# Attention and feed-forward layer on one core: batches overlapped at their ends, and the eight value products of a block in one run

### Which function is being tuned?

```python
x = x + attn(layernorm(x))
    q, k, v = x @ Wq + bq, x @ Wk + bk, x @ Wv + bv          # 8 heads of 64, 1024 tokens
    weights = softmax(einsum('bdsh,bdth->bdst', q, k) / sqrt(8))
    feats = einsum('bdst,bdth->bdsh', weights, v)
    attn = feats @ Wo + bo
x = x + ffn(layernorm(x))
    h = silu(x @ Wg.T) * (x @ Wu.T)                           # 1408 wide, weights unpacked from 4 bits
    y = h @ Wd.T;  ffn = y / sqrt(mean(y * y) + 1e-6)
```

### What was edited?

The attention is written as stages: a first, a body (looped twice) and a last. A stage holds the scores of one batch and, among them as filler, what was the tail of the batch before: the values of its last two blocks (block numbers -2 and -1), the output projection, the second normalisation and the transposes. Only the last stage has a tail. The filler is laid out by groups of two units. The eight value products of each head in a block, two halves before, stand in one run in the first group of the block two later, followed by the product that sums the exponentials. Because the values of the next batch are written while the last pair of heads still needs the old ones, v is laid out by pairs and the last pair is copied to a slot of its own by ScalarE. The transposes of x1 move from max_psum into the two-bank ring, x1_parts gets a buffer of its own, and the sums of six blocks of each batch, and now of all eight in the first three, are inverted by way of the small DMA moves. Four of the eight "v" projections of a batch are made before its first scores' group, where it was two.

```diff
@@ -23,15 +23,28 @@
 UNITS = BLOCKS * ST
 CHUNKS = BATCH * SEQ // NC
 CT = NC // P
-EARLY_V = 2
+EARLY_V = 4
 
 STATS_UNITS = tuple(2 + 4 * i for i in range(ST))
 SCALES_UNIT = STATS_UNITS[-1] + 2
 NORM_UNITS = (40, 41, 42, 43, 46, 47, 48, 49)
-XT_UNITS = (44, 45, 46, 47, 50, 52, 53, 54)
-
-QK_UNITS = ((2, 4, 10, 12), (18, 20, 26, 28), (34, 36, 37, 42), (50, 58, 60, 61))
-V_UNITS = (0, 1, 3, 5, 6, 7)
+
+
+
+GROUPS_A = UNITS // 2
+WO_GROUPS = (5, 5, 6, 7, 8, 9, 10, 11)
+SCALE_GROUPS = (6, 6, 7, 8, 9, 10, 11, 12)
+NORM_X1_GROUPS = (7, 7, 8, 9, 10, 11, 12, 13)
+X1T_GROUPS = (8, 9, 9, 10, 11, 12, 13, 14)
+RESIDUAL_GROUPS = (0, 1, 2, 3, 7, 7, 8, 9)
+RESIDUAL_GROUP = 24
+MOVE_GROUP = 12
+
+
+QK_GROUPS = ((1, 2, 6, 7), (10, 13, 14, 15), (17, 18, 19, 21), (25, 27, 29, 30))
+V_GROUPS = (0, 1, 2, 3)
+NEXT_V_GROUPS = (29, 30, 31, 31)
+XT_GROUPS = (22, 22, 23, 23, 25, 25, 26, 26)
 AHEAD = 9
 LATE_DOWN = AHEAD - 3
 
@@ -52,32 +65,39 @@
         self.turns = [len(uses[k::banks]) for k in range(banks)]
 
 
-def attention_schedule(last):
-
-
-    filler = {g: [] for g in range(UNITS)}
+def attention_fillers(has_before, has_next):
+
+
+    filler = {g: [] for g in range(GROUPS_A)}
+    for c in range(-2 if has_before else 0, BLOCKS - 2):
+        filler[4 * (c + 2)] += [("pv", c, 0), ("pv", c, 1), ("sum", c)]
     for i in range(EARLY_V, ST):
-        filler[V_UNITS[i - EARLY_V]].append(("v", i))
-    for c in range(BLOCKS - 2):
-        filler[ST * (c + 2)] += [("pv", c, 1), ("sum", c)]
-    if not last:
+        filler[V_GROUPS[i - EARLY_V]].append(("v", i))
+    if has_before:
         for i in range(ST):
-            filler[XT_UNITS[i]].append(("xt", i))
-    for p in range(PAIRS - 1 if last else PAIRS):
-        for n, g in enumerate(QK_UNITS[p]):
-            filler[g].append(("qk", (p + 1) % PAIRS, n))
-    for c in range(BLOCKS - 1):
-        filler[ST * (c + 1) + ST - 1].append(("pv", c, 0))
-
-    tail = [("pv", BLOCKS - 2, 1), ("sum", BLOCKS - 2), ("spread", BLOCKS - 1)] + [("wo", i) for i in range(4)]
+            filler[WO_GROUPS[i]].append(("wo", i - ST))
+        for i in range(ST):
+            filler[X1T_GROUPS[i]].append(("x1t", i - ST))
+    if has_next:
+        for i in range(ST):
+            filler[XT_GROUPS[i]].append(("xt", ST + i))
+    for p in range(PAIRS if has_next else PAIRS - 1):
+        for n, g in enumerate(QK_GROUPS[p]):
+            filler[g].append(("qk", p + 1, n))
+    if has_next:
+        for i, g in enumerate(NEXT_V_GROUPS):
+            filler[g].append(("v", ST + i))
+    return filler
+
+
+def attention_tail():
+    tail = [("pv", BLOCKS - 2, 0), ("pv", BLOCKS - 2, 1), ("sum", BLOCKS - 2), ("spread", BLOCKS - 1)] + [("wo", i) for i in range(4)]
     tail += [("pv", BLOCKS - 1, 0), ("pv", BLOCKS - 1, 1), ("sum", BLOCKS - 1), ("x1t", 0), ("x1t", 1)]
     for i in range(2, ST):
         if i + 2 < ST:
             tail.append(("wo", i + 2))
-        elif not last:
-            tail.append(("v", i + 2 - ST))
         tail.append(("x1t", i))
-    return filler, tail
+    return tail
 
 
...
+
+    class Stage:
+
+
+        def __init__(self, before, has_next, lead, tail):
+            self.has_before, self.has_next, self.tail = before is not None, has_next, tail
+            self.filler = attention_fillers(self.has_before, has_next)
+            uses = lead + [u for g in range(GROUPS_A) for u in self.filler[g]] + tail
+            self.uses = uses = [u for u in uses if u[0] in IN_RING and u[0::2] != ("pv", 1)]
+            start = before.end if before else 0
+            self.end = (start + len(uses)) % 2
+            self.bank = {u: (start + n) % 2 for n, u in enumerate(uses)}
+            self.turns = [sum(self.bank[u] == k for u in uses) for k in range(2)]
+            self.turn = {u: sum(self.bank[o] == self.bank[u] for o in uses[:n]) for n, u in enumerate(uses)}
+            if before:
+
+                back, own = len(before.uses) - before.uses.index(("qk", PAIRS, 3)), ("qk", 0, 3)
+                self.bank[own], self.turn[own] = (start - back) % 2, -((back + 1) // 2)
+
+            self.order = {u: n for n, u in enumerate(u for u in uses if u[0] != "pv")}
+
+    lead = [("xt", i) for i in range(ST)] + [("qk", 0, n) for n in range(4)] + [("v", i) for i in range(EARLY_V)]
+    first = Stage(None, True, lead, [])
+    body = Stage(first, True, [], [])
+    last = Stage(body, False, [], attention_tail())
+    assert body.end == first.end
...
-        v = sb("v", [P, ST, F])
+
+
+        v = sb("v", [P, PAIRS + 1, ST, P])
         neg_max = sb("neg_max", [P, 2 * CT])
...
+        x1_parts = sb("x1_parts", [P, 2, 2, KT, P], f32r)
...
-        x1_parts = probs[:, 0, ST - 2:].bitcast(f32r).rearrange("p s n (k t) -> p s n k t", k=KT)
...
+        def stages(eng, program):
+            program(Place(first, 0, 0))
+            with eng.Fori(0, BATCH - 2) as loops:
+                program(Place(body, loops + 1, loops))
+            program(Place(last, BATCH - 1, BATCH - 2))
 
...
+            def program(ph):
+                for G in range(GROUPS_A):
+                    c, j = G // 4, G % 4
+                    if c or ph.has_before:
+                        part_sums(ph, c - 1, (1, ) if j == 0 else (2 * j, 2 * j + 1))
+                    if ph.has_before:
+                        for i in range(ST):
+                            if SCALE_GROUPS[i] == G:
+                                scale_of_x1(ph, i - ST)
+                            if RESIDUAL_GROUPS[i] == G:
+                                add_residual(ph, i - ST)
+                    if j == 3 and (c >= 2 or ph.has_before):
+                        scale_feats(ph, c - 2)
+                    if ph.has_next and G == SCALES_UNIT // 2 + 1:
                         for half in range(2):
                             tiles = slice(half * ST // 2, (half + 1) * ST // 2)
-                            pool.wait_ge(var_ready, b + 1)
+                            pool.wait_ge(var_ready, ph.b + 1)
                             nc.gpsimd.tensor_tensor(rstd[:, tiles], var_eps[:, tiles], minus_half[:], ALU.pow
                                                     ).then_inc(rstd_ready, 1)
-                        pool.wait_ge(rstd_ready, b * 2 + 2)
...
+            def move_last_pair(ph):
+
+                if ph.has_before:
+                    act.wait_ge(values_done, ph.b * (2 * BLOCKS) + VALUES)
+                for n in range(2):
+                    use = ("v", ST - 1 - n)
+                    act.wait_ge(emptied[ph.bank(use)], ph.empty(use))
+                nc.scalar.activation(v[:, PAIRS], v[:, PAIRS - 1], ACT.Copy).then_inc(last_pair_moved, 1)
+
+            def normalise_x1(ph, i):
...
+            def high_x1(ph, i):
+                use = ("x1t", i)
+                act.wait_ge(parts_stored[i % 2], ph.b * (32 * ST // 2) + (STORED + 32 * (i // 2)))
+                act.wait_ge(general_done, ph.done(use))
+                nc.scalar.activation(x1_parts[:, i % 2, 0], general_psum[:, ph.bank(use), :].rearrange(
                     "p (k t) -> p k t", k=KT), ACT.Copy).then_inc(x1_high_ready, 1)
 
-            act.sem_inc(raw_done, 2)
...
+            def program(ph):
+                for G in range(GROUPS_A):
+                    c, j = G // 4, G % 4
+                    copy_scores(ph, 2 * G)
+                    copy_scores(ph, 2 * G + 1)
+                    for use in ph.filler[G]:
                         if use[0] == "xt":
-                            copy_out(use, b)
-                    if g >= ST:
-                        for t in (g % ST, g % ST + 1):
-                            exponentials(g // ST - 1, t, b)
-                    for use in uses:
+                            copy_out(ph, use)
+                    if c or ph.has_before:
+                        for t in (2 * j, 2 * j + 1):
+                            exponentials(ph, c - 1, t)
+                    for use in ph.filler[G]:
                         if use[0] == "qk":
-                            copy_out(use, b)
-                        if use[0] == "sum" and use[1] < DIRECT:
-                            copy_values(use[1], b)
-                for use in tail:
+                            copy_out(ph, use)
+                        if use[0] == "sum":
+                            copy_values(ph, use[1])
+                        if use[0] == "x1t":
+                            high_x1(ph, use[1])
+                    if ph.has_before:
+                        for i in range(ST):
+                            if NORM_X1_GROUPS[i] == G:
...
+                if kind == "sum" and direct(ph, use[1]):
                     c = use[1]
                     p, tok = place(c)
...
+            dve.sem_inc(max_done, MAXED)
+            dve.sem_inc(x1_split, SPLIT)
+            dve.sem_inc(x1_shift_ready, SHIFTED)
+
+            def program(ph):
+                for G in range(GROUPS_A):
+                    c, j = G // 4, G % 4
+                    if c or ph.has_before:
```

(232 more changed lines are left out.)

328 lines of the change are left out of this document (156 added, 172 removed).

### What does the profiler show before the change?

The page is one execution under the profiler, slowest core; times in us unless marked ns, Lnnn a source line. Parts: engine busy times, 40 slices in busy tenths (PEclk is TensorE's granted clock), DMA queues, the critical chain, the costliest instruction groups (busy, mean ns, idle before and its releaser), DMA issues. The chain is left out here.

```text
span 1902.6 us, 23210 instructions
## 1 busy us (share of the span) xinstructions
PE 1676.1 (88%) x6342; PEld 861.3 (45%) x6342; DVE 1356.6 (71%) x1659; ACT 1097.6 (58%) x1539; POOL 1141.9 (60%) x704
## 2 busy tenths in 40 slices
PE   2999998799989889999889998757999999999995
PEld 2433343333333333334333333325667667666664
DVE  6268876347786436888445767635998998998996
ACT  2247674136675225767324767425777778777774
POOL 0037665207756504767521767624988988988985
PEclk7999999899999899999989999877999999999996
DMA  8200101310010230110140000137101201202101
GB/s 295 93 17 29 34 23 51 101 56 28 23 40 12 76 119 17 34 34 18 50 133 1 6 12 12 50 106 297 45 24 65 88 17 72 88 17 72 44 14 52
DMA packets 80772, 112.52 MB, mean 59 GB/s; under 512 B 10914, under 2 KB 44202, under 8 KB 79786
## 3 DMA queue, kind: packets, MB, share of 16 engines
q1 hardware_dynamic: 80682, 111.44, 17.7%
HBM read 69.01 MB, written 42.30 MB: 59 GB/s over the span
## 5 line engine op out<-in xcount | busy, mean ns | idle before, releaser
L519 POOL TENSOR_TENSOR part_sum<-part_sum,probs 128x1024 f32<-128x1024 f32 x192 | 453.5, 2362 | 157.4 <-ACT probs L623 147.2
L1403 PE MATMUL ffn_psum<-x_parts,w 128*128 (+1 forms) x1408 | 361.6, 402 | 36.9 <-DMA x_parts<-x_parts_scratch 16.5
L619 ACT ACTIVATE probs<-score_psum 128x1024 f32<-128x1024 f32 x256 | 249.7, 1022 | 224.3 <-PE score_psum L942 213.1
L1224 POOL TENSOR_TENSOR gate_up_sum<-part 128x512 f32<-128x512 f32 x176 | 269.3, 1532 | 98.9 <-DVE part L1344 98.1
L942 PE MATMUL score_psum<-qT,kT 64*128 64x512 f32 x1024 | 275.3, 655 | 46.4 <-DVE run_max L722 35.3
L1403 PEld LDWEIGHTS ffn_psum<-x_parts,w 128*128 128x128 f32 x1408 | 258.7, 189 | 126.3 <-DVE part L1344 25.4
L733 DVE TENSOR_TENSOR probs<-probs,max_psum 128x1024 f32<-128x1024 f32 x256 | 298.2, 1205 | 24.2 <-PE max_psum L962 24.2
L623 ACT ACTIVATE probs<-probs 128x1024 f32<-128x1024 f32 x256 | 260.5, 1058 | 82.2 <-DVE probs L733 79.7
L722 DVE TENSOR_TENSOR run_max<-score_psum,run_max 128x1024 f32<-128x1024 f32 x192 | 234.8, 1223 | 96.7 <-ACT probs L619 91.4
L1344 DVE SCALAR_TENSOR_TENSOR part<-ffn_psum,consts,part 128x512 f32<-128x512 f32 x352 | 248.1, 741 | 54.2 <-PE ffn_psum L1403 28.6
L903 PE MATMUL general_psum<-probs,v 128*64 128x512 f32 x1024 | 241.0, 613 | 18.4 <-ACT probs L623 17.5
(11 more groups left out here) (97 smaller groups left out, 1885.0 us busy)
## 6 DMA issues: line engine op xcount, KB each, us to landing
x_parts_scratch<-probs SPq DMA_DIRECT2D x64, 256.0 KB, 2.8
x_parts<-x_parts_scratch SPq DMA_DIRECT2D x7, 2048.0 KB, 7.9
x_in<-in_L_attn_x_dram SPq DMA_DIRECT2D x48, 256.0 KB, 2.7
ffn_values<-stage SPq DMA_DIRECT2D x33, 256.0 KB, 3.5
w<-ffn_values SPq DMA_DIRECT2D x11, 768.0 KB, 14.4
residual<-in_L_attn_x_dram SPq DMA_DIRECT2D x32, 256.0 KB, 2.8
x_scratch<-x_out SPq DMA_DIRECT2D x32, 256.0 KB, 2.1
residual<-x_scratch SPq DMA_DIRECT2D x8, 1024.0 KB, 5.2
```

Of the source, the lines that this page charges most:

```text
L519: nc.gpsimd.tensor_tensor(part_sum[:], part_sum[:], probs[:, c % 2, t], ALU.add).then_inc(part_sum_step, 1)
L619: nc.scalar.activation(probs[:, c % 2, t], score_psum[:, g % 2], ACT.Copy).then_inc(raw_done, 1)
L1224: nc.gpsimd.tensor_tensor(gate_up_sum[:, s, which, :], part[:, s, 2 * which, :], part[:, s, 2 * which + 1, :], ALU.add).then_inc((gate_sum ...
L1403: last = nc.tensor.matmul(psum[:, bank, :], w[:, i, which * KT + k, :], x_part(ph.chunk_of(use), part, k), start=part == 0, stop=part == 1)
```

### What were the times without the change?

| quantity | value |
| --- | --- |
| median of 3 runs | 1902.78 us (1902.23 to 1904.62) |
| the profiled execution's own time | 1904.44 us |
| span of the profile | 1902.6 us |
| granted TensorE clock, mean | 0.943 |
| PE busy (matmul) | 1676.1 us, 88% |
| DVE (VectorE) busy | 1356.6 us, 71% |
| POOL (GpSimd) busy | 1141.9 us, 60% |
| ACT (ScalarE) busy | 1097.6 us, 58% |

### What was predicted before the run?

TensorE was taken to bound the kernel. Some 87 us at three batch ends, less about 4 us three times kept, left 75; less 9 given back, 66 us off 1902.8 gave 1836 us, range 1808 to 1862.

### Faster or slower?

Change in run time: -2.4%.

| quantity | before | after |
| --- | --- | --- |
| median | 1902.51 us (1901.96 to 1904.62) | 1857.68 us (1857.51 to 1857.97) |
| ratio, 95% interval | | 0.9763 [0.9746, 0.9779] |
| span of the profile | 1902.6 us | 1855.4 us |
| granted TensorE clock, mean | 0.943 | 0.958 |
| PE busy | 1676.1 us | 1652.1 us |

The kernel became 44.8 us faster, where 66 us had been forecast; the time lies inside the range of 1808 to 1862 us. Windows of the kernel after, cut where the scores of a batch begin (first stage, the two turns of the loop, the scores of the last stage, its tail from 1150 us, the feed-forward part); the columns are those of the earlier trace rows.

A forecast was written before the change was run, and what follows sets the result against it.

The forecast's parts named there:

- The overlap: Laying three batch ends among the next batch's scores was to bring 75 us, after what is kept.
- the idle time and slow products of three batch ends: At three batch boundaries, about 26 us each plus 3.46 us of wait for featsT could go: some 87 us.
- the loop's turn: Issue wait where the loop turns, 3.83 us in the trace; forecast to stay, about 4 us three times.
- the idle time at the ends: Each of the first three batch ends wastes about 16 us of TensorE idle time, with 2 us more at the next head.
- the way to the other side: Transposes in the shared two-bank ring wait behind softmax work: 96 us back, ending near 1932 us; chance of slower 0.05.
- The misread period: A whole batch period was taken as 318.20 us, holding 290.30 us of TensorE work.
- The slow products: At each of the first three batch ends, the lower TensorE clock wastes 8 us (0.16 of 50.10).
- What the run of eight gives back: Six or so light blocks in the first and last batch lose 1 to 2 us each, about 9 us.

### Why was the prediction right in direction and off in size?

- **The overlap is the main cause of the gain, but it brought three quarters of what was forecast.** The prediction put the idle time and slow products of three batch ends at 87 us, kept 12 us for the loop's turn, and so had 75 us from laying each end among the next batch's scores. (Its own terms, 26 and 3.46 us at each end, add up to 88 us.) With the overlap alone, the run of eight undone, the kernel took 1843.7 us, 56 us less than before (60 us between the profiles); with the run, the change gained 44.8 us. The two batches in the loop measured 306.8 and 303.0 us before and 281.4 and 282.1 us after, close to the 25 us an end. The third end, shared by the first and the last batch, is where it fell short: the two batches took 608.1 us before, 591.4 us with the overlap alone, and 608.6 us in the changed kernel.
- **The term that missed most is the idle time at the ends, with new waits put at nothing.** Of the 75 us, 51 us were to be idle time of TensorE. With the overlap alone its idle time fell by 37.5 us in the profile (226.5 to 189.0). Most of the old waits at the ends went (for the exponentials from 17.5 to 4.4 us, for featsT, the scaled features ahead of the output projection, from 23.4 to 7.5, for the parts' split from 21.7 to 10.0), but 16.7 us of waits came that the kernel before did not have: a product of the ring waits until VectorE has added an earlier output projection to the residual. The sum had no term for these; the prediction named them only as the way to the other side, at 96 us. So 15 to 19 us of the missing 21 lie here, and 2 to 5 us in the price of the run of eight. That the new waits are the whole of the shortfall was not isolated.
- **The misread period did not matter.** The prediction called a window of 318 us a whole period; a period is 306.8 us, and both hold the same 27.9 us of idle time, which is what the sum used.
- **The slow products came out right in total, partly by luck.** Forecast were 8 us at each of three ends, 24 us. PE's busy time fell by 24.0 us with the same 6342 matmuls (22.9 us with the overlap alone), and the granted clock rose from 0.943 to 0.958; but the two stages in the loop gave 10.9 and 9.7 us of it, and all the rest of the kernel 3.4 us. In the kernel before, eight value products took 1.79 us in a steady run (5.37 us for 24) and 3.68 us behind a wait of 4.38 us. The Trainium skill, TensorE: Matmul & The Clock Gate, "What's actually happening", says that an idle array runs at 1.2 GHz and a busy one at 2.4 GHz; the trace agrees.
- **The loop's turn was counted wrong, in the kernel's favour.** The prediction kept some 12 us for it. It was 9.7 us before, and the trace after shows no such wait: the next batch's first scores stand right behind the maximum's transposes. With the overlap alone it appeared once, with 2.84 us. That the overlap hides the turn is read from the traces, not tried.
- **What the run of eight gives back was right in place and cause, and too small.** It was put at 9 us, as six light blocks (blocks with almost no filler) in the first and last batch at 1 to 2 us. With the run replaced by halves, the first half of a block's value products back in the last group of the next block, the time fell by 11 to 14 us: the last stage with its tail took 15.4 us less and the first 1.8 us less, and the two in the loop together 3.5 us more. A light block of the last batch takes 28.0 us with the run of eight and 24.3 us with halves, 3.7 us each, because nothing is left in the block's last group while VectorE still has two subtractions and two maxima to do (4.8 us a group); the maximum's transposes then wait, 18.6 us in ten places. So the run of eight by itself makes this change worse, not better.
- **Where that cost would be without the overlap.** The run of eight alone, on the kernel before, cost 115 us (2014.7 us). In the changed kernel many last groups hold other filler. With two projections of queries and keys moved out of two of them in each stage, the changed kernel took 1893.3 us, 36 us more.
- **The waits in the ring.** Two PSUM banks in turn hold the results of all filler products, so a product waits until its bank has been emptied. In the changed kernel PE waits 8.7 us in four places for a bank whose output projection VectorE has not yet added to the residual (3.2 us in each stage of the loop, 1.9 us in the last, 0.3 us in the tail), and 3.6 us for the reduced maximum. VectorE's timeline shows the row of x_out at 422.58 us, 3.0 us after the transpose that follows that product began at 419.58 us: it comes behind two subtractions, two maxima and the statistics.

```profile
416.79 2.35 DVE L822 TENSOR_TENSOR probs<-probs,max_psum 128x1024 f32<-128x1024 f32 x2
...
419.06 2.47 DVE L811 TENSOR_TENSOR run_max<-score_psum,run_max 128x1024 f32<-128x1024 f32 x2
...
419.58 0.60 PE L1027 MATMUL general_psum<-ident,xn 128*128 128x128 f32 x4
...
421.45 0.68 DVE L774 BATCH_NORM_STATS2 stats<-x_in 128x6 f32<-128x512 f32 x1
...
422.58 0.69 DVE L855 TENSOR_TENSOR x_out<-general_psum,residual 128x512 f32<-128x512 f32 x1
...
423.41 0.86 PE L1027 MATMUL general_psum<-ident,xn 128*128 128x128 f32 x4 [3.22 <-DVE x_out L855]
```

  The Trainium skill, PSUM — Partial Sum Buffer, "Engine vs sequencer instructions", says that the queues of ScalarE, VectorE and GpSimd are strictly first in, first out; these rows agree for VectorE. Spreading the transposes of x1 over one group more gave 1860.2 us, no gain: the wait moved to the projection of the queries (10.0 us, where it was 1.4 us). What the ring costs in all was not isolated. Nor was the last batch's tail, which is 3 us longer after from its first output projection to the feed-forward part (85.2 us, 82.1 us before). Its waits for the split of x1's parts are not the reason (9.6 us after, 10.3 us before); new there is a transpose that waits 4.2 us for featsT.

### What carries over to other kernels?

An engine's idle time at a stage's end can be read off before the change, but overlapping the stages does not bring it in whole: here 56 of 75 us came, and the forecast needs a term for the new waits of products whose buffers are emptied by an engine that now serves two stages. What filler (products that can stand between the scores) is worth depends on where it stands: put it where the bounding engine would wait for a chain on another engine (here behind the last scores of a block, ahead of the maximum's transposes), and spread it before gathering it. Two parts of one change should be judged apart, since here one gained 56 us and the other cost 11 to 14 us beside it, and 115 us without it.

### What was not expected of the hardware?

The cost of many short waits can be larger than the waits. With the run of eight alone, idle waits at the maximum's transposes came to 78.3 us, but the kernel was 115 us slower: PE was busy 40 us more in the attention with the same products, at a granted clock of 0.91 instead of 0.94. With the two projections per stage moved out of the last groups it was 21.3 us of waits and 10.4 us of busy time. It is not always so: the changed kernel has 18.6 us of such waits and the same kernel with halves none, and PE was busy for 1652.1 and 1653.2 us.
